# A wait that orders GpSimd's scaling behind VectorE's rounding, and first loads issued beside the constants

## The edit

GpSimd gets a wait in front of each scaling of a value part: the rounding of the part before must be done. The constants lose their own barrier: their block now holds SyncE's first loads too, with the key and value weights in eight chunks instead of two halves, and ScalarE, VectorE and TensorE take the weights chunk by chunk. The attention steps of the first stage come two steps later in the order (`DELAY`), tile 2 and VectorE's part of tile 0 come ahead of the tokens, and the steps are shared out as 61/16/18/8 instead of 59/16/20/8. The raw weights move to an area of `common` behind the two context buffers.

```diff
-def stage_constants(env):
+def stage_constants(env, kv):
     ...
     with nc.Block() as block:
+        @block.sync
+        def _(sp):
+            kv.sync_begin(sp)
+
...
-    def sync_begin(self, sp, w_raw):
+    def sync_begin(self, sp):
         ins = self.env.ins
         for side in range(2):
             f = slice(side * D, (side + 1) * D)
-            sp.dma_start(w_raw[:, :, f], ins["L1_xattn_Wkv"].rearrange("(c p) n -> p c n", p=P)[:, :, f]).then_inc(self.w_loaded[side], 16)
-            if side == 0:
-                self.load(sp, 0)
+            for c in range(ND):
+                sp.dma_start(self.w_raw[:, c, f], ins["L1_xattn_Wkv"][c * P:(c + 1) * P, f]).then_inc(self.w_loaded[side][c], 16)
+                if side == 0 and c == 0:
+                    self.load(sp, 0)
+        sp.dma_start(self.bkv[:], bcast_rows(ins["L1_xattn_bkv"], P)).then_inc(self.bias_loaded, 16)
+        self.load(sp, 1)
 
     def sync_more(self, sp):
-        sp.dma_start(self.bkv[:], bcast_rows(self.env.ins["L1_xattn_bkv"], P)).then_inc(self.bias_loaded, 16)
-        for g in range(1, self.RAW):
+        for g in range(2, self.RAW):
             self.load(sp, g)
...
             for m, (a, b) in enumerate(((hi, self.w_hi), (hi, self.w_lo), (lo, self.w_hi))):
+                if j == 0 and m == 0:
+                    self.env.nc.tensor.wait_ge((self.wk_ready, self.wv_ready)[side], c + 1)
...
-    def scalar_begin(self, act, w_raw):
+    def scalar_begin(self, act):
         for side in range(2):
-            act.wait_ge(self.w_loaded[side], 16)
             f = slice(side * D, (side + 1) * D)
-            self.env.nc.scalar.copy(self.w_hi[:, :, f], w_raw[:, :, f]).then_inc(self.w_hi_ready, 1)
-            for t in (range(self.LG), range(self.LG, self.FIRST))[side]:
-                self.scalar_split(act, t)
+            for c in range(ND):
+                act.wait_ge(self.w_loaded[side][c], 16)
+                self.env.nc.scalar.copy(self.w_hi[:, c, f], self.w_raw[:, c, f]).then_inc(self.w_hi_ready, 1)
+                if (side, c) in ((0, 0), (0, ND - 1), (1, ND - 1)):
+                    self.scalar_split(act, 0 if (side, c) == (0, 0) else 1 + side)
...
-            dve.wait_ge(self.w_hi_ready, side + 1)
-            nc.vector.tensor_tensor(self.w_lo[:, :, f], w_raw[:, :, f], self.w_hi[:, :, f].bitcast(F32), ALU.subtract).then_inc(ready, 1)
+            for c in range(ND):
+                dve.wait_ge(self.w_hi_ready, side * ND + c + 1)
+                nc.vector.tensor_tensor(self.w_lo[:, c, f], self.w_raw[:, c, f], self.w_hi[:, c, f].bitcast(F32), ALU.subtract).then_inc(ready, 1)
...
+    DELAY = 2
+    assert len(events) == PERIOD * (PAIRS - 1) + STEPS + DELAY
 
     def steps(j):
 
-        return [(i, j - i * PERIOD) for i in range(PAIRS) if 0 <= j - i * PERIOD < STEPS]
+        return [(i, j - DELAY - i * PERIOD) for i in range(PAIRS) if 0 <= j - DELAY - i * PERIOD < STEPS]
...
                 for j in range(2):
                     kv.tensor(pe, j)
+                for j in range(2, DELAY + 1):
+                    kv.tensor(pe, j)
                 tokens()
...
-                kv.vector_begin(dve, w_raw)
+                kv.vector_begin(dve)
+                kv.vector(dve, 0)
                 dve.wait_ge(x_loaded, 16)
...
-    SHARES = [59, 16, 20, KeysValues.EVENTS - 95]
+    SHARES = [61, 16, 18, KeysValues.EVENTS - 95]
...
                             pool.wait_ge(v_loaded[n % V_RING], 16 * (n // V_RING + 1))
+                            if n:
+                                pool.wait_ge(vq_ready, n)
                             v_ = vin[:, n % V_RING, 0:b - a, :]
...
-        stage_constants(env)
-        env.end_stage()
         loads = KeyValueLoads(env)
```

More of the change, by code:

```diff
@@ L218 @@
     SPLITS, RAW = 3, 3
+    W_AT = 4 * ND * BANK
     LOADS, GROUPS = -(-KT // LG), -(-KT // GT)
@@ L240, in __init__ @@
         self.vacc, self.vtop = env.vmax, sb("vtop", [P, D])
-        self.w_loaded, self.bias_loaded = [sem("w_k_loaded"), sem("w_v_loaded")], sem("bias_loaded")
+        self.w_loaded, self.bias_loaded = [[sem(f"w_{n}_loaded{c}") for c in range(ND)] for n in "kv"], sem("bias_loaded")
+        self.w_raw = env.common[:, self.W_AT:self.W_AT + 2 * ND * D].rearrange("p (c n) -> p c n", c=ND)
         self.raw_loaded = [sem(f"raw_loaded{i}") for i in range(self.RAW)]
@@ L341, in tensor @@
         nc, ident = self.env.nc, self.env.ident
-        if j == 0:
-            pe.wait_ge(self.wk_ready, 1)
         if j < KT:
@@ L358, in tensor @@
         if j < KT:
-            if j == 0:
-                pe.wait_ge(self.wv_ready, 1)
             if j >= 2:
@@ L424, in gpsimd, with vector_begin @@
                                     ALU.subtract).then_inc(self.lo_ready, 1)
-    def vector_begin(self, dve, w_raw):
+    def vector_begin(self, dve):
         nc = self.env.nc
@@ L509, in batch_cross_attention @@
     STEPS = NORM_AT + 6
-    assert len(events) == PERIOD * (PAIRS - 1) + STEPS
+    DELAY = 2
+    assert len(events) == PERIOD * (PAIRS - 1) + STEPS + DELAY
     def steps(j):
-        return [(i, j - i * PERIOD) for i in range(PAIRS) if 0 <= j - i * PERIOD < STEPS]
+        return [(i, j - DELAY - i * PERIOD) for i in range(PAIRS) if 0 <= j - DELAY - i * PERIOD < STEPS]
     with ExitStack() as ctx:
@@ L529, in batch_cross_attention @@
         cx = cx_flat.rearrange("p (i u t d) -> p i u t d", i=2, u=2, t=CB)
-        w_raw = cx_flat.rearrange("p (c n) -> p c n", c=ND)
         aT = sb("attnT", [P, MT, 2, C])
@@ L556, in load_cT @@
                         sp.dma_start(cT[n % 2][:, u, :, 0:w], ins["ctxT"].rearrange("(c p) k -> p c k", p=P)[:, :, k:k + w]).then_inc(cT_loaded[n % 2], 16)
-                kv.sync_begin(sp, w_raw)
                 sp.dma_start(env.x_all[:], ins["x"].rearrange("b c d -> (b c) d").rearrange("(i p) d -> p i d", p=P)).then_inc(x_loaded, 16)
@@ L656, in _ @@
                         attention_step(i, k)
-                    if j >= 2:
+                    if j > DELAY:
                         kv.tensor(pe, j)
@@ L702, in attention_step @@
                             nc.scalar.activation(x1[:, n, :], x1[:, n, :], ACT.Relu, bias=bcoef[:, 3:4], scale=bcoef[:, 2:3]).then_inc(relu_ready, 1)
-                kv.scalar_begin(act, w_raw)
+                kv.scalar_begin(act)
                 act.wait_ge(var_ready, 1)
@@ L709, in _ @@
                     nc.scalar.copy(x1T[:, c, :], xT_ps[c % XT]).then_inc(x1T_ready, 1)
-                act.wait_ge(kv.wk_ready, 1)
-                act.wait_ge(kv.wv_ready, 1)
+                act.wait_ge(kv.wk_ready, ND)
+                act.wait_ge(kv.wv_ready, ND)
                 for n in range(2):
@@ L821, in _ @@
                         attention_step(i, k)
-                    kv.vector(dve, j)
+                    if j:
+                        kv.vector(dve, j)
 def batch_self_attention(env, kv, events):
@@ L1434, in stage_front @@
         kv = loads.kv = KeysValues(env, ctx)
+        stage_constants(env, kv)
         with ExitStack() as xctx:
```

## What the kernel has to compute

```python
def _L0_xattn_ref(x1, x2, x1_2, conv_w, conv_b, bn_gamma, bn_beta):
    energy = jnp.einsum('bcn,bmn->bcm', x1, x2)
    attn = jax.nn.softmax(energy, axis=-1)
    attn = attn / (RENORM_EPS + attn.sum(axis=1, keepdims=True))
    x_r = jnp.einsum('bcm,bmn->bcn', attn, x1_2)
    ...

def _L1_xattn_ref(x, cond, Wq, bq, Wkv, bkv, Wp, bp):
    q = (x @ Wq + bq).reshape(1, B * N, H, hd)
    kv = (cond @ Wkv + bkv).reshape(1, -1, 2, H, hd)
    k, v = (kv[:, :, 0], kv[:, :, 1])
    ...
    q = _fq_sym(q, axis=-1)
    k = _fq_sym(k, axis=-1)
    v = _fq_sym(v, axis=2)      # scale to +-127, round, scale back
    attn = jnp.einsum('bhqd,bhkd->bhqk', q, k)
    attn = jax.nn.softmax(attn.astype(jnp.float32), axis=-1)
    attn = _fq_unsigned(attn, axis=-1)
    out = jnp.einsum('bhqk,bhkd->bhqd', attn, v)
    ...

x = x + _L0_xattn_ref(_layernorm(x), ctx_2048, ctx_2048, ...)
x = x + _L0_attn_ref(_layernorm(x), ...)
x = x + _L0_ffn_ref(_layernorm(x), ...)
x = x + _L1_xattn_ref(_layernorm(x), ctx_2048, ...)
x = x + _L1_attn_ref(_layernorm(x), ...)
x = x + _L1_ffn_ref(_layernorm(x), ...)
```

## Baseline

| | before |
|---|---|
| median of 3 runs | 1439.41 us (1422.55 to 1446.59) |
| profiled execution | 1420.82 us |
| span of its slowest core (core 4) | 1419.1 us (cores 1401.4 to 1419.1) |
| granted TensorE clock, core 4 | 0.942 of full speed |
| busy in the span | PE 86%, VectorE (DVE) 71%, GpSimd (POOL) 36%, ScalarE (ACT) 33% |
| DMA | 286.54 MB, mean 202 GB/s |
| value loads, issue to landing | 5.6 us median, 48 loads |
| cross attention, middle | about 935 to 1165 us |

### One profiled run, no edit

One profiled execution on the slowest core, in us unless ns is written; L12 is line 12 of the kernel. 1 busy time (PEld: TensorE's weight loads), 2 busy tenths in 40 slices (PEclk: granted clock), 3 DMA queues, 4 the chain that ended last, 5 costly groups with the idle time before them and its releaser, 6 DMA issues. The chain is left out here.

```text
span 1419.1 us, 18540 instructions; the slowest of 8 cores (1401.4 to 1419.1 us)
## 1 busy us (share of the span) xinstructions
PE 1216.1 (86%) x6692; PEld 799.7 (56%) x6723; DVE 1006.2 (71%) x1957; ACT 462.4 (33%) x718; POOL 515.8 (36%) x457
## 2 busy tenths in 40 slices
PE   4899989999999979997999999755777776898857
PEld 3475675675766757555666666423555453366612
DVE  3587685686696986569676667857898993677831
ACT  2131231232222232222222222225687792631011
POOL 2344343343444534324343334226544541051200
PEclk9899999999999989998999999988999997998979
DMA  8788988979657546313899946477888887985000
GB/s 231 222 219 204 256 241 210 244 238 279 172 162 195 141 117 213 104 45 104 256 281 276 275 143 194 105 234 267 278 270 264 288 284 266 346 247 197 1 5 4
DMA packets 186282, 286.54 MB, mean 202 GB/s; under 512 B 16264, under 2 KB 117256, under 8 KB 186064
## 3 DMA queue, kind: packets, MB, share of 16 engines
q1 hardware_dynamic: 171648, 256.76, 61.4%
q10 hardware_dynamic: 14544, 28.59, 6.9%
HBM read 219.62 MB, written 65.71 MB: 201 GB/s over the span
## 5 line engine op out<-in xcount | busy, mean ns | idle before, releaser
L337 PE MATMUL banks<-kv_w_hi,kv_ctxT_hi 128*128 128x512 f32 x808 | 341.5, 423 | 25.7 <-POOL kv_ctxT_lo L403 17.2
L337 PE MATMUL banks<-kv_w_hi,kv_ctxT_lo 128*128 128x512 f32 x808 | 322.3, 399 | 0.0
L337 PE MATMUL banks<-kv_w_lo,kv_ctxT_hi 128*128 128x512 f32 x808 | 321.8, 398 | 0.0
L418 POOL TENSOR_TENSOR kv_kn<-kv_kn,kv_ks 128x512 f32<-128x512 f32 (+1 forms) x101 | 106.1, 1051 | 383.3 <-DVE kv_kn L467 383.3
L337 PEld LDWEIGHTS banks<-kv_w_hi,kv_ctxT_hi 128*128 128x128 f32 x808 | 155.7, 193 | 90.7 <-issue 62.7
L396 ACT CAST kv_k<-kv_r 128x512 bf16<-128x512 f32 (+1 forms) x101 | 62.1, 615 | 382.5 <-DVE kv_r L475 382.5
L403 POOL TENSOR_TENSOR kv_ctxT_lo<-kv_ctxT,kv_ctxT_hi 128x512 fp32r<-128x512 f32 (+1 forms) x101 | 132.0, 1307 | 147.0 <-ACT kv_ctxT_hi L373 147.0
L337 PEld LDWEIGHTS banks<-kv_w_hi,kv_ctxT_lo 128*128 128x128 f32 x808 | 155.1, 192 | 36.3
L337 PEld LDWEIGHTS banks<-kv_w_lo,kv_ctxT_hi 128*128 128x128 f32 x808 | 156.1, 193 | 28.8 <-issue 1.0
L1672 POOL TENSOR_TENSOR ca_values<-ca_values,ca_v_scale_inv 128x1088 f32<-128x1088 f32 (+1 forms) x48 | 118.9, 2482 | 113.4 <-DMA ca_values<-v_d 103.2
L459 DVE TENSOR_TENSOR kv_kn<-banks,kv_bias 128x512 f32<-128x512 f32 (+1 forms) x101 | 69.3, 686 | 105.7 <-PE banks L337 105.4
(11 more groups left out here) (398 smaller groups left out, 1905.8 us busy)
## 6 DMA issues: line engine op xcount, KB each, us to landing
kv_ctxT<-ctxT SPq DMA_DIRECT2D x50, 512.0 KB, 9.9
v_d<-kv_values SPq DMA_DIRECT2D x25, 1024.0 KB, 8.3
kA_d<-kv_k SPq DMA_DIRECT2D x50, 512.0 KB, 8.0
common<-ctxT SPq DMA_DIRECT2D x24, 1024.0 KB, 16.3
common<-ctx ACTq DMA_DIRECT2D x48, 512.0 KB
common<-kA_d SPq DMA_DIRECT2D x45, 512.0 KB, 6.1
ca_values<-v_d SPq DMA_DIRECT2D x40, 544.0 KB, 5.6
kB_d<-kv_k SPq DMA_DIRECT2D x25, 512.0 KB, 10.1
```

What stands on the lines that cost most here:

```text
L337: last = self.env.nc.tensor.matmul(bank, a[:, c, :], b[:, c, f], start=c == 0 and m == 0, stop=c == ND - 1 and m == 2)
L418: nc.gpsimd.tensor_tensor(heads, heads, repeat(self.ks[j % 2][0:n, 0, :].rearrange("p (h a) -> p h a", a=1), 2, HD), ALU.mult).then_inc(se ...
```

## Measured

Run time went down by 0.77%.

The changed kernel takes 1412.38 us as the median of 21 runs (1404.92 to 1481.63), the kernel before 1422.55 us as the median of 21 (1415.54 to 1507.71). The ratio of the two is 0.9923, with a 95% interval of 0.9898 to 0.9948: some 11 us faster; it compares only executions in which all cores kept the usual granted clock, while the medians hold the slower ones too. The 1439.41 us that stand ahead of the prediction were the median of only three of these runs, and 17 us too high.

What follows compares the result with a forecast made beforehand. The prediction took VectorE to set the pace in the middle of the cross attention (119.0 of 125 us busy). From 1439 it took 10 for that stage, 6 for the start and 4 for the base: 1419 us, between 1400 and 1434.

Steps and rivals of the forecast that it cites:

- probable gain of under 2%: Whole kernel: faster by over 2% given 0.27, within 2% 0.69, slower 0.04.
- predicted 36 us of stalls: VectorE, cross attention: 48 roundings averaging 1.47 us instead of 0.72 alone, 36 us of stalling the wait would prevent.
- The first two pairs lose 5 us: Cross attention: first two pairs round at nearly every step, a chain of 3.4 us per part, about 5 us lost.
- A steady pair falls from 29 to 25.5 us: Cross attention: a pair needs some 25.5 us of VectorE instead of about 29; six pairs give 20 us.
- twice 1.2 us a pair: Cross attention: VectorE waits about 1.2 us for scaling where roundings lie one step apart, twice a pair.
- more waiting for keys: Cross attention: DMA engines are 0.85 busy, so a faster stage waits more for keys; 10 us counted as left.
- TensorE begins 6 us earlier: Kernel start: loads go out some 3.5 us earlier and the first chunk needs no whole megabyte; TensorE begins 6 us earlier.
- Nearly all of that carries: From TensorE's start to 490 us: it is 438.5 of 460 us busy, so the 6 us head start carries.
- Moving two steps between stages: Attention steps shared among the stages: moving two of them was claimed to be neutral.
- The base: Whole kernel: measured median 1439.4 lies above the profiled 1420.8 us, so 4 us more were taken off.

## Looking back

### Why the time came out as predicted, and which steps did not

The forecast was 1419 us, between 1400 and 1434, with a probable gain of under 2%; measured were 1412.4 us and a ratio of 0.9923. The direction and the range held. The size did not: from its own base of 1439.4 the forecast took 20 us off, 16 of them for the change; measured are 11.

**Main cause: GpSimd's wait.** With the wait alone, put into the kernel before, the ratio was 0.9918 (0.9903 to 0.9932), 11.6 us; the whole change has 0.9923. The scores of the cross attention take 239 to 241 us in all five profiles that have the wait and the full scaling, and 250 and 251 in the two without the wait. The mechanism was read rightly. A rounding on VectorE that meets a running GpSimd scaling stands still until the scaling ends (2.58 us instead of 0.72). Over the 48 roundings VectorE was busy 69.2 us before and 35.2 after (medians of the eight cores). 34 of the predicted 36 us of stalls went. What became of these 34 us, by medians of the eight cores: 17 went into VectorE's waits for GpSimd in front of the roundings (7.2 before, 24.1 after), 3.5 into a tiny product that still stalls (9.4 and 12.9), 3.5 into waits for scores between 950 and 1140 us (8.4 and 11.9). That leaves 10, and the stretch of the scores fell by 9.5.

The Trainium skill, "SBUF — State Buffer", section "Who interferes with whom", says that VectorE in a two-port mode, or with two inputs in SBUF, and a GpSimd instruction share one port pair as an exclusive lock: whoever is first keeps it for the whole instruction. The traces behave so: the rounding waits out the scaling to its end, the product of two inputs of one element per partition does the same (1.79 instead of 0.16 us), and the moves of 1024 scores out of PSUM take 1.20 to 1.23 us with and without a scaling beside them. That the rounding runs in a two-port mode no view shows.

**The first two pairs lose 5 us: wrong.** A chain of 3.4 us for each part was expected to be slower than before. It is 3.6 us per part (from the first to the twelfth rounding 39.7 us), but before it had been nearly as long, 39.0: the stalls had made the same chain. From the bias of pair 0 to that of pair 2 the stretch went from 74.9 to 71.3 us. It gained 3.6 us instead of losing 5.

**A steady pair falls from 29 to 25.5 us: wrong.** It fell from 29.0 to 27.7. The 25.5 did not follow from the forecast's own terms: 36 us of stalls over eight pairs are 4.5 a pair, less 2.4 of waits leaves 2.1, which gives 26.9 and some 13 us for six pairs instead of 20. The terms were sized nearly right: the roundings of a steady pair went from 9.3 to 4.3 us, and the waits, said to be twice 1.2 us a pair, measured 11.5 us over six pairs, or 1.9 a pair. Two things were left out. The tiny product ahead of each pair's bias still runs into a scaling: 12.9 us for the eight, 9.4 before. And VectorE's own work is not the only limit. It now waits 11.9 us for scores in 190 us of the stage (8.4 before), and TensorE, ahead of its first score matmuls, 15.1 us for key loads (12.0 before). With the scaling cut to one tile of each part, so that GpSimd hardly matters, a steady pair still took 27.0 us. Behind the stalls lay the next limit, only 2 us away, and with GpSimd out of the way it showed as TensorE waiting for the key loads (27.0 us in 190). No run made these loads faster, so that they alone set this limit is argued and not shown. The discount for "more waiting for keys", from 15 us to 10, was the right idea. But that the stage's gain came out right (10 forecast; 9.5 in the profiles, 11.6 in time) was luck: 20 us were said for the six pairs and some 6 came, and 5 us were said to be lost in the first two, where 3.6 were gained.

**TensorE begins 6 us earlier: nearly right.** It began 5.0 us earlier (16.9 to 11.9). ScalarE could not start before 8.78 us, since all engines join behind SyncE's issues, as said.

**Nearly all of that carries: not borne out by the whole, and not settled.** In the profiles of before and after, the last key and value projection ends at 898.7 and 898.4 us, as if the lead were gone. That is largely the clock of this one execution: every core of it spent 43 to 75 us at a granted clock of 0.81 before 899 us, and TensorE was busy 840.4 us up to the last projection. In the seven other profiles, that of before and a second one of the changed kernel among them, no core shows such a stretch, and TensorE is busy 833.5 to 835.6 us up to that point. Away from this clock the lead is visible: the front part of the change, run without the wait, had its last projection at 891.4 us (896.6 with the wait alone, on the same chip), and a ratio of 0.9978 (0.9959 to 0.9998), 3.1 us. With the start of the changed kernel held back by 10.0 us the kernel was 8.7 us slower, give or take some 4 (0.9983 against 0.9922, on one chip). So the start counts. Yet the whole change measured no faster than the wait alone, twice (0.9923 and 0.9922 against 0.9918). The intervals, of 0.15 to 0.25% to each side, leave room for the 3 us as well as for their loss; what remains of the head start in the whole change stays open.

Moving two steps between stages was called neutral, and that step missed in the profiles. In the expert stage TensorE was 10.8 us less busy without them, but from the first router product to the last expert product the stage was only 7.7 us shorter (158.5 us before, 150.7 in both profiles of the changed kernel). The 3.1 us between are added idle time, which takes back part of what the new front saves at the start (up to the first product of the self attention TensorE idles 47.5 us before, 44.3 with the wait alone, and 36.3 to 38.0 with the new front). One piece of it is a single wait of 4.3 us for VectorE, which stands behind a reduction of 3.9 us. Giving the experts their 20 steps back, at the cost of the queries, kept this wait (4.3 us idle in 162.5) and brought nothing (0.9937), as the first score then waited for the queries.

**The base.** The 4 us taken off for a median above the profiled time should have been 17. Three runs were too few to know the level, and the undershoot here and the overshoot in the gain together made the time look closer than the reasoning was.

### What to carry to other kernels

Look for instructions of one form whose duration varies by a factor of two to four: here 0.65 to 3.01 us for a rounding, the long ones ending just behind the end of a GpSimd instruction. A single wait that places the GpSimd work between two of VectorE's touch points takes the stall away and pays, though it isn't free. But price the gain by what is left after the new waits and the next limit, and not by the stall: 34 us of VectorE time were worth some 10 here, as 17 of them came back as waits for the ordered work, 3.5 in a product left unordered, and 3.5 as waits for scores. And a head start at the front of a long chain of joined stages has to be measured at its end, in timed runs of that part alone: five microseconds there, run alone, were worth 3.1 (0.3 to 5.8), and could not be found in the whole.

### What the runs showed of the hardware that was not expected

TensorE's granted clock has a third value beside 1.00 and 0.50 of 2.4 GHz, and in one execution only. In the profile of the changed kernel, core 3, after 9 us of busy matmuls, 15 us have 0.81 (the columns are those of the busy time by stretch):

```profile
14.00:21.50 7.50, 7.50 (x31) 6.04 (x30) 7.33 (x13) 3.28 (x5) 4.38 (x7) 1.00 1.02 323
21.50:36.50 15.00, 14.33 (x65) 11.51 (x65) 10.77 (x22) 2.37 (x5) 0.49 (x1) 0.81 0.81 259
```

A matmul that takes 0.39 us in the first line takes 0.43 in the second. The same code on another chip, core 3 of the second profile of the changed kernel, has 1.00 over the same stretch:

```profile
21.50:36.50 15.00, 14.19 (x74) 10.70 (x74) 11.47 (x23) 2.26 (x5) 1.09 (x2) 1.00 0.91 272
```

Such stretches, of 15.1 us at most, come five to seven times per core in that execution, on all eight cores, and in none of the seven other profiles, before included. For the matmuls up to the last projection TensorE was busy 840.4 us in it, against 833.5 to 835.6 in the others: 5 to 7 us more. That is as much as the head start it was to show, and a lead of 5 us can't be judged from two profiles. The Trainium skill, "TensorE: Matmul & The Clock Gate", section "Seeing it yourself", tells of a third state of 13/16 of the full clock, set by a limiter of peak current once three cores of a die run dense matmuls. The figure agrees with the 0.81. That this state holds as long as the load lasts does not agree with these runs: it came for at most 15.1 us at a time, and in seven profiles of nearly the same load on all eight cores it did not come. The measurement decides here.

The lock also works the other way round, at a lower price: a scaling of the kernel before that began 0.09 us after a rounding took 2.96 instead of 2.50 us.
